# Moving the loads of expert tiles on the DMA queue: rows behind the transposes, weights ahead of the stores

### What does this kernel compute?

```
probs = softmax(xt @ Wg);  wts, idx = top_k(probs, 2)
h1 = gelu(einsum('td,edf->etf', xt, W1) + b1)        # per expert, F = 512
ye = einsum('etf,efd->etd', h1, W2) + b2
moe_out = sum over the two chosen experts of wts * ye
```

### What was edited?

`window_in` is split in two. `rows_in(w)` reads the map and loads the rows. For w of 2 and more it waits for the `taken` of window w - 2's transposes in place of that window's `y_taken`. `weights_in(w)` waits for `y_taken` of w - 2 as before and loads the weights. The expert numbers read from the map are kept in a table of their own in between, as the block numbers were already.

Within a window w (w0 to w5) SP now does at slot 4 `rows_in(w + 2)`, and at slot 7 `weights_in(w + 2)` and behind it the stores of w. `begin(0)` and `begin(1)` do `rows_in` and `weights_in` one after the other, at the slots that they had. What is loaded, the buffers, and the programs of all other engines stay the same.

```
             blocks, experts = {}, {}
-            def window_in(w):
+            def rows_in(w):
...
                 if w == 0:
                     for done in xs_zero + ys_zero:
                         sp.wait_ge(done, 16)
+                if w >= 2:
+                    u = use(members(w - 2)[0], "x")
+                    sp.wait_ge(u.taken, u.after)
+                for n in members(w):
+                    i = n % TILES
+                    both = sp.value_load(TMAP[i:i + 1, group % 2:group % 2 + 1], min_val=0, max_val=E * (BLOCKS - 1) - 1)
+                    blocks[n], experts[n] = both >> 3, both & (E - 1)
+                    sp.dma_start(XT[:, w % 2, i % WIN, :], XS[group % 2].rearrange("(b p) n -> b p n", p=P)[blocks[n]]).then_inc(xt_in[w % 2], 16)
+
+            def weights_in(w):
+                if w == 0:
                     for e in range(E - 4, E):
                         sp.wait_ge(w_out[e % 4], 16 * (e // 4 + 1))
                 if w >= 2:
                     sp.wait_ge(y_taken.sem, y_taken.at(w - 2, 1))
                 for n in members(w):
-                    i = n % TILES
-                    both = sp.value_load(...)
-                    blocks[n], expert_at = both >> 3, both & (E - 1)
-                    sp.dma_start(XT[:, w % 2, i % WIN, :], ...).then_inc(xt_in[w % 2], 16)
-                    sp.dma_start(WB[:, ring(n), :], WS[expert_at]).then_inc(w_in[ring(n)], 16)
+                    sp.dma_start(WB[:, ring(n), :], WS[experts[n]]).then_inc(w_in[ring(n)], 16)
...
-            def pass_on(n):
-                w = window(n)
-                window_out(w)
-                if w % WINDOWS + 2 < WINDOWS:
-                    window_in(w + 2)
+            def next_rows(n):
+                if goes_on(n):
+                    rows_in(window(n) + 2)
+            def next_weights(n):
+                if goes_on(n):
+                    weights_in(window(n) + 2)
+            def rows_out(n):
+                window_out(window(n))
...
-                    window_in(group * WINDOWS + i)
+                    rows_in(group * WINDOWS + i)
+                    weights_in(group * WINDOWS + i)
...
-            TILE = {7: (tile_step(0, pass_on),)}
+            TILE = {4: (tile_step(0, next_rows),), 7: (tile_step(0, next_weights), tile_step(0, rows_out),)}
             GROUP = {82: (begin(0),), 94: (begin(1),), 179: (keep(0),), 181: (keep(1),)}
```

More of the change, by code:

```diff
@@ L506, in clear @@
                 sp.dma_start(rows_of, XT[:, 0, 0:1, :].to_broadcast([P, BLOCKS * TW // P, C])).then_inc(done, 16)
-            blocks = {}
-            def window_in(w):
+            blocks, experts = {}, {}
+            def rows_in(w):
                 group, i = divmod(w, WINDOWS)
@@ L524, in window_in @@
                 for n in members(w):
-                    i = n % TILES
-                    both = sp.value_load(TMAP[i:i + 1, group % 2:group % 2 + 1], min_val=0, max_val=E * (BLOCKS - 1) - 1)
-                    blocks[n], expert_at = both >> 3, both & (E - 1)
-                    sp.dma_start(XT[:, w % 2, i % WIN, :], XS[group % 2].rearrange("(b p) n -> b p n", p=P)[blocks[n]]).then_inc(xt_in[w % 2], 16)
-                    sp.dma_start(WB[:, ring(n), :], WS[expert_at]).then_inc(w_in[ring(n)], 16)
+                    sp.dma_start(WB[:, ring(n), :], WS[experts[n]]).then_inc(w_in[ring(n)], 16)
             def window_out(w):
@@ L535, in window_out, with goes_on @@
                                  YT[:, w % 2, n % TILES % WIN, :]).then_inc(y_out[w % 2], 16)
-            def pass_on(n):
-                w = window(n)
-                window_out(w)
-                if w % WINDOWS + 2 < WINDOWS:
-                    window_in(w + 2)
+            def goes_on(n):
+                return window(n) % WINDOWS + 2 < WINDOWS
+            def next_rows(n):
[6 more added lines that the diff above has]
+                window_out(window(n))
             def store(b):
```

### What does the profiler show before the change?

One profiled execution on the slowest core, in us unless ns is written; L12 is line 12 of the kernel. 1 busy time (PEld: TensorE's weight loads), 2 busy tenths in 40 slices (PEclk: granted clock), 3 DMA queues, 4 the chain that ended last, 5 costly groups with the idle time before them and its releaser, 6 DMA issues. The chain is left out here.

```text
span 1061.8 us, 15480 instructions
## 1 busy us (share of the span) xinstructions
PE 830.0 (78%) x5245; PEld 512.3 (48%) x5245; DVE 658.8 (62%) x1331; ACT 589.1 (55%) x984; POOL 422.5 (40%) x545
## 2 busy tenths in 40 slices
PE   2166888778877888999998899889988898747760
PEld 1143445344434445555556455655554555546760
DVE  3528757875787677867876798589665673211101
ACT  1123455535643568768766877687667777423330
POOL 4454215325522543264327336843260370035005
PEclk9576797768766889999989999899899999977885
DMA  6400231990000042232213223405132352538742
GB/s 194 126 10 1 90 99 46 292 288 30 1 1 1 30 149 83 84 112 84 82 58 103 90 83 108 137 16 160 58 102 80 100 156 78 166 127 266 228 151 59
DMA packets 99164, 109.59 MB, mean 103 GB/s; under 512 B 7647, under 2 KB 83086, under 8 KB 99086
## 3 DMA queue, kind: packets, MB, share of 16 engines
q1 hardware_dynamic: 94990, 100.20, 30.1%
q0 software_dynamic: 4096, 8.40, 2.4%
HBM read 72.63 MB, written 35.93 MB: 102 GB/s over the span
## 5 line engine op out<-in xcount | busy, mean ns | idle before, releaser
L1380 DVE TENSOR_REDUCE QA<-psB 128x2 f32<-128x1024 f32 x256 | 312.0, 1219 | 153.1 <-PE psB L1076 152.2
L894 ACT ACTIVATE PT<-psB 128x1024 f32<-128x1024 f32 x256 | 261.8, 1023 | 146.3 <-PE psB L1092 145.5
L1076 PE MATMUL psB<-KT,Q 24*128 24x512 f32 x512 | 140.4, 543 | 31.4 <-DVE QA L1380 30.8
L1092 PE MATMUL psB<-Q,KT 32*128 32x512 f32 x512 | 136.4, 529 | 30.7 <-ACT PT L894 24.2
L1104 PE MATMUL psV<-PT,VA 128*32 128x512 f32 x1024 | 157.3, 690 | 0.4
L1169 PE MATMUL psA<-MX,WB 128*128 128x128 f32 x736 | 107.9, 305 | 22.7 <-ACT H L922 17.3
L922 ACT ACTIVATE H<-psA,WB 128x128 f32<-128x128 f32 x368 | 102.3, 377 | 28.4 <-PE psA L1169 27.9
L1092 PEld LDWEIGHTS psB<-Q,KT 32*128 32x128 f32 x512 | 50.4, 193 | 133.8 <-ACT PT L894 79.5
L1169 PEld LDWEIGHTS psA<-MX,WB 128*128 128x128 f32 x736 | 100.3, 217 | 30.0 <-issue 16.5
L1179 PE MATMUL psY<-WB,H 128*128 128x128 f32 x736 | 99.1, 282 | 0.7 <-ACT H L922 0.7
L1179 PEld LDWEIGHTS psY<-WB,H 128*128 128x128 f32 x736 | 89.2, 193 | 19.4 <-issue 14.0
(11 more groups left out here) (195 smaller groups left out, 1340.7 us busy)
## 6 DMA issues: line engine op xcount, KB each, us to landing
WB<-w_rows SPq DMA_DIRECT2D x92, 578.0 KB, 5.0
pairs<-XT SPq DMA_DIRECT2D x2, 4608.0 KB, 16.9
outs<-XT SPq DMA_DIRECT2D x2, 4608.0 KB, 30.1
XT<-pairs SPq DMA_DIRECT2D x92, 64.0 KB
outs<-YT SPq DMA_DIRECT2D x92, 64.0 KB
w_rows<-WB SPq DMA_DIRECT2D x8, 578.0 KB, 3.1
X<-in_L_attn_x_dram SPq DMA_DIRECT2D x8, 256.0 KB, 2.9
H<-in_L_ffn_W_dram SPq DMA_DIRECT2D x8, 256.0 KB, 4.2
```

The costliest lines, as they stand in the source:

```text
L894: act.activation(PT[:, (c % 2) * G + j:(c % 2) * G + j + 2, :], psT, ACT.Exp, scale=SCALE).then_inc(t_taken.sem, 1)
L1076: pe.matmul(psS[:, h, :], chunk(Q1[r, g, :], c), KT[r, g, :], start=True, stop=True).then_inc(s_full.sem, 1)
L1092: pe.matmul(psT[:, h, :], chunk(KT[r, g, :], c), Q2[r, g % 2, :], start=True, stop=True).then_inc(t_full.sem, 1)
L1380: dve.tensor_reduce(QA[:, c, g * G + j:g * G + j + 2, RM], psS, AX_X, ALU.max).then_inc(s_taken.sem, 1)
```

### What were the times without the change?

| | us |
|---|---|
| median of 3 runs (lowest to highest) | 1064.16 (1063.00 to 1066.33) |
| the profiled execution's own time | 1063.83 |
| its span, first to last instruction | 1061.8 |

### Faster or slower?

The kernel now needs 1.5% less time.

| | before | changed |
|---|---|---|
| median of the runs, us (lowest to highest) | 1065.01 (1063.00 to 1066.33) | 1049.22 (1047.81 to 1053.28) |
| the profiled execution's own time, us | 1063.83 | 1050.41 |
| its span, us | 1061.8 | 1048.3 |

The ratio of the times is 0.9853, with a 95% interval of 0.9828 to 0.9878: 1.5% faster. The forecast was 1048.1 us, with a range of 1044.5 to 1057.5. There are four runs of each kernel here, one more of the kernel before than stood ahead of the prediction.

What follows compares the result with a forecast made beforehand. TensorE's waits for rows in the last group's even windows, and the lower clock behind them, were taken as the bound. Terms 18.2 + 1.9 - 1.8 - 1.3 + 0.66 - 2.0 = 15.7 us took 1063.83 to 1048.1 us, range 1044.5 to 1057.5.

Steps and rivals of the forecast that it cites:

- (a): Last group's w2, w4, w6: waits for rows vanish, weights stay hidden, each falls to 7.20 us; gain 18.2 us.
- (b): Window w0 of the last group: three rows go ahead of the three weights in the opening call; gain 1.9 us.
- (c): Window w1 of the last group: its loads queue on SP behind w2's rows; cost 1.8 us (0 to 3.2).
- (d): Window w5, last group: weights leave late behind an output store waiting for the combination; cost 1.3 us (0 to 4).
- (e): Window w5 of group 2, beside the last attention work: the transposes' wait for rows goes; gain 0.66 us.
- (f): Last stage: gathers and stores share the memory path, so some weights come late; cost 2.0 us (0 to 4).
- (g): Everywhere else, including the core stage's group changes: no effect, 0 us.
- Rival C: Core stage group changes: w2's rows hold back w1's weights and TensorE stops in attention; slower, 1069.7 us, chance 0.04.
- Rival A: Last group's w1 to w6: transfers become the bound; 1055.1 to 1061.6 us, centre 1056; chance 0.21 shared with another rival.

Runs made afterwards that it cites:

- rows only: Changed kernel with the stores put back ahead of the weights at slot 7, rows still going out behind the transposes; ratio 0.9876, median 1052.67 us.
- w1 opened first: Changed kernel with the opening call of w1 moved from slot 94 to 91, ahead of w2's rows; ratio 0.9845, median 1048.37 us.
- no map read: On top of "w1 opened first", SP reads no map, block and expert being fixed numbers, with the same transfers; last stage 67.5 us.
- output stores later: Changed kernel with both output stores moved from slots 179 and 181 to 184, behind w5's weights; ratio 0.9895, median 1054.38 us.
- second trace of the changed kernel: The changed kernel run once more, unedited, on the same chip as the next kernels; ratio 0.9889, median 1052.61 us, last stage 75.8 us.
- half the weights: On top of "w1 opened first", weight loads from w2 of the first group on omit the first layer's 512 of 1156 columns; last stage 69.0 us.

### Why was the prediction right, and where not?

The total was right within 1.1 us of the median, but that is partly luck. Between the profiled executions, which the terms were written for, the gain is 13.4 us and not 15.7: the span is shorter by 13.5, of which 12.1 lie in the last stage and 1.5 before it, and those 1.5 are less than what the start of the stage varies by. The gain of (a) was met and the losses were larger than forecast.

(a) The three waits: forecast 18.2 us. Measured by the marks: 39.76 us for w2, w4 and w6, 21.64 after, 18.12. The clock went up with the waits, as said. Within the last stage, all of the gain but that of (b) is here, and "rows only" shows which edit it belongs to. One assumption under it failed: that SP has the weights out 0.0 to 1.2 us after YT of w. In w5 and w6 they began to leave 3.2 and 3.4 us after it, because SP was still issuing.

(b) w0: forecast 1.9, measured 1.7. The wait for rows fell by 2.7 us (13.44 to 10.74), and the first layer then waited 1.79 us where it had 0.58. The term had reckoned with both.

(c) w1: forecast a loss of 1.8, measured 5.06 and 5.09. The sign was YT of w1 within 1 us of 973; it came at 975.29. The mechanism held: SP's order, and "w1 opened first" takes it back. The sum of the pauses was right too: 1.76 + 1.21 us against the usual 0.58 + 0.43 are 2.0 us more. Where they fell was not: the three blocks were out by 963.0, not 964.4, and the first two tiles waited, 3.8 and some 5.5 us after the issue of their blocks, while the term had looked at the third only. What the term left out is the clock. The matmuls of the first layer took 1.13 + 4.16 instead of 3.18 us and those of the second 3.71 instead of 2.84, 3.0 us. The text had the price of a fallen clock ready, 2.15 us, but laid it on a rival and not on the pauses that it forecast itself. With the clock held the term would have been about right (2.27 us in "rows only").

(d) w5: forecast a loss of 1.3, measured 2.5 in one trace and 0.56 in the other, by the same fault: about 0.6 of pauses, and 1.9 of clock if it falls. Of the cause the term had one half. The store was to wait for the combination, but in the first trace it did not, and in the second only 0.5 us: busy with stores and rows, SP came to it when the combination had just ended. Either would have made the weights this late, for in "no map read", with SP relieved, the store waited 2.7 us and the weights left 2.7 us late. That they stand behind the store is right: with the stores later w5 took 7.54 and 7.20 us.

(e) The transposes of w5 of group 2: forecast 0.66. The pause is gone:

```profile
909.40 0.55 PE L1175 MATMUL psA<-ident,XT 128*128 128x128 f32 x3
```

They start 1.32 us earlier than in the earlier trace rows, but 0.58 of that was there already at the context product before them, at 908.41, which stood at 908.99. The rest, 0.74, is near the 0.66. In the second trace of the changed kernel the same stages ended later than before the change, so no time can be put to it.

(f) Other late weights: forecast 2.0. Measured 0.2 in the first trace (w3, w6, w7) and 0.4 in the second (w6). It was the middle of a range for want of anything better. With (c) and (d) the three terms come to 5.1 forecast and 7.8 measured in the first trace.

(g) Elsewhere nothing: right. Before the last stage no wait of TensorE for rows is listed in either trace of the changed kernel. At the group change of the earlier trace rows w1's weights now go out from 812.22 on, and the transposes of w1 come at 824.58, 21.3 us behind those of w0, as before. Rival C had no case.

Rival A named one half of what makes the weights late, but not its size: w2 to w6 ran at 267 to 293 GB/s, and but for w5 with pauses within tenths of a microsecond of the usual ones. Its sign, a share above 0.95 with waits for weights, was there in w1 alone in the first trace. And with SP relieved a share of 1.00 left w2 to w4 at 7.20. No rival named SP's queue. Row loads of 1.15 us, weight loads of 0.60 and stores of 0.44 sum to 6.6 us of issuing per window of 7.2, all of it from the rows of before. I used these numbers for (c) and never added them up.

As to the page of the Trainium skill weighed in the prediction, DMA: Bandwidth & Descriptors, Specifications: the runs do not bear out about 358 GB/s as a limit. w1 moved 359 and 364 GB/s in the two traces, and 375 GB/s over 9.47 us in "rows only", and the measurements decide. Either way the 326 GB/s that I took from the fullest stretch of before was not the path's limit, and little was left of term (f), as the estimate from the page had it.

### What carries over to other kernels?

When a wait is removed from an in-order queue, add up all that the queue issues per period and compare it with the new period, not only with the old one: here 6.6 us against 13 became 6.6 against 7.2, and the transfers need 5.8 to 6.9 of the 7.2. A load that frees itself early (here the rows) should not be placed ahead of an opening that others wait for. Every pause of TensorE that a forecast leaves standing needs two prices, with the clock held and with the clock fallen, for here they were 2.3 and 5.1 us in w1, and 0.6 and 2.5 in w5.

### What did the runs show of the hardware?

- Pauses of little over 1 us can be enough for the lower clock, with the rest of the window busy. It fell in w1 with 1.76 and 1.21 us (first trace) and with 1.75 and 0.74 (second), and in w5 with 1.21 and 0.48. It held with 0.78, 0.31 and 0.28 us (w5, second trace), but also with 1.40, 0.35 and 1.32 (w1 of "rows only"), 1.51, 0.78 and 0.31 (w5 of the same) and 1.44, 0.77 and 0.29 (w6 of "output stores later"). The pauses alone don't decide it; what else does is left open.
- SP's own issuing takes longer in some stretches. Three stores take 1.31 us in the earlier trace rows and 1.33 in most windows with half the weights, but 1.48 to 2.26 in w0 to w4 of the changed kernel, and three weight loads 1.50 to 2.28. It goes with a full path only loosely: in "rows only", at a share of 0.93 and 308 GB/s (970 to 1015 us), the three stores took 1.30 to 1.66. Whether the share, the number of transfers not yet landed or something else does it is not shown.
- The transfers of one core reached 375 GB/s over 9.47 us (w1 of "rows only", share 1.01).
